# Attention: a step's last projection in bank 0 behind the transposes, turned blocks evicted by VectorE ahead of the denominator

### What is the reference?

```python
xn = layernorm(x)                                   # x: 4 x 2048 x 2048
nq, nkv = rmsnorm(xn @ w_cq), rmsnorm(xn @ w_ckv)   # 1536 and 512 wide
q = concat(nq @ w_dq_nope, rope(nq @ w_dq_rope))    # 16 heads, 128 + 64
k = concat(nkv @ w_dk_nope, rope(xn @ w_k_rope))
v = (nkv @ w_dv) / sqrt(2048)                       # 16 heads, 128
probs = softmax(where(causal, q @ k.T / sqrt(192), -inf))
s = (probs @ v) @ w_proj
g = silu(gelu(round(xn @ W1.T / 0.1) * 0.1) @ W2.T)
out = x + s * g
```

### Which lines change?

A step's last KV product, where it has two, is written to bank 0 instead of the ring and is issued after TR; so is the last key product that precedes the loops. The high and low halves of it follow at the end of the step on ScalarE and VectorE. VectorE copies all turned blocks, ahead of `denom`; ScalarE copies none, and from step 4 on takes the step's first KV product between its second and third exponential. PV waits for bank 0 to be read, and KV in bank 0 for the PV result before it.

```diff
--- before.py
+++ after.py
@@ -317,20 +317,29 @@
 
 
 
-    USES = [("kv", item[3]) for item in K0]
+
+    USES, KV_BANK0 = [("kv", item[3]) for item in K0], [K0[3][3]]
     for u in range(128):
-        USES += [("kv", item[3]) for item in kv_items(u // 8, u % 8)]
+        items = [("kv", item[3]) for item in kv_items(u // 8, u % 8)]
+        USES += items[:1]
         if u >= 2:
             USES += [("tr", (u - 2, x)) for x in range(len(turns(u - 2)))]
+        USES += items[1:]
+        KV_BANK0 += [n for _, n in items[-1:]]
     USES += [("tr", (126, x)) for x in range(4)] + [("tr", (127, x)) for x in range(4)]
     TURN0, n_turns = [], 0
     for u in range(128):
         TURN0.append(n_turns)
         n_turns += len(turns(u))
-    U_BANK, U_PREV, last_use = {}, {}, {}
-    for n, use in enumerate(USES):
-
-        bank = 1 + n % 3 if use[0] == "kv" or use[1][0] < 127 else 1 + use[1][1] % 2
+    U_BANK, U_PREV, last_use, n_ring = {}, {}, {}, 0
+    for use in USES:
+        if use[0] == "kv" and use[1] in KV_BANK0:
+            bank = 0
+        elif use[0] == "kv" or use[1][0] < 127:
+            bank, n_ring = 1 + n_ring % 3, n_ring + 1
+        else:
+
+            bank = 1 + use[1][1] % 2
         U_BANK[use], U_PREV[use] = bank, last_use.get(bank)
         last_use[bank] = use
 
@@ -886,6 +895,9 @@
             is_k, h, j, n = item
             e.wait_ge(wsub, J_KV + 2 * h + (1 if is_k else 2))
             use_free(e, ("kv", n))
+            if n in KV_BANK0 and n >= 12:
+
+                e.wait_ge(o_lo, 2 * h - 1 if not is_k else 2 * (h - 1))
             bk = banks[U_BANK[("kv", n)]]
             if is_k:
                 for kc in range(4):
@@ -939,7 +951,11 @@
                 n_turned = TURN0[8 * h + 4 * g + 4] if 8 * h + 4 * g + 4 < 128 else n_turns
                 e.wait_ge(te_hi, n_turned // 2)
                 e.wait_ge(te_lo, n_turned // 2)
-                e.wait_ge(kv_lo, 4 + 8 * h + 4)
+
+                if h + 1 < H:
+                    e.wait_ge(kv_lo, 8 * h + (16 if g else 12))
+                else:
+                    e.wait_ge(kv_lo, 4 + 8 * h + 4)
                 if 2 * h + g:
                     e.wait_ge(o_lo, 2 * h + g)
             for j in range(nk):
@@ -962,12 +978,14 @@
         for h in range(H):
             for i in range(8):
                 SC(h, i)
-                for item in kv_items(h, i):
+                for item in kv_items(h, i)[:1]:
                     KV(item)
                 for step in pv_steps(h, i):
                     PV(*step)
                 if 8 * h + i >= 2:
                     TR(8 * h + i - 2)
+                for item in kv_items(h, i)[1:]:
+                    KV(item)
         TR(126)
 
         def PJ(nt, kc, tt):
@@ -1300,9 +1318,8 @@
 
             pt_free(e, u)
             for x, (lo, b0, nb) in enumerate(turns(u)):
-                if lo:
-                    e.wait_ge(tr_mm, TURN0[u] + x + 1)
-                    e.tensor_copy(turned(u, x), loaded(u, x)).then_inc(te_lo, 1)
+                e.wait_ge(tr_mm, TURN0[u] + x + 1)
+                e.tensor_copy(turned(u, x), loaded(u, x)).then_inc(te_lo if lo else te_hi, 1)
 
         def o_low(h, g):
             i = 2 * h + g
@@ -1317,14 +1334,16 @@
                 row_max(u)
                 if u:
                     p_low(u - 1)
+                for item in kv_items(h, i)[:1]:
+                    kv_low(item)
+                if u >= 2:
+                    t_evict(u - 2)
                 denom(u)
-                for item in kv_items(h, i):
-                    kv_low(item)
                 for ph, g, half in pv_steps(h, i):
                     if half:
                         o_low(ph, g)
-                if u >= 2:
-                    t_evict(u - 2)
+                for item in kv_items(h, i)[1:]:
+                    kv_low(item)
         p_low(127)
         t_evict(126)
         t_evict(127)
@@ -1531,22 +1550,15 @@
             else:
                 e.activation(v_t(h, 0, 4 * j, 512), o, AF.Copy, scale=V_SCALE).then_inc(kv_hi, 1)
 
-        def exps(u):
+        def exps(u, c0, c1):
+
             e.wait_ge(nm_d, u + 1)
             if u >= 2:
                 e.wait_ge(p_lo, u - 1)
-            for ch in range(CH[u], CH[u + 1]):
+            for ch in range(CH[u] + c0, CH[u] + c1):
                 bank, w, k0, c0 = CHUNKS[ch]
                 e.activation(p_t(u, c0, w), banks[bank][:, 0:w], AF.Exp, bias=nm_t(u), scale=1.0,
                              accum_out=den_t(u, ch - CH[u])).then_inc(e_d, 1)
-
-        def t_evict(u):
-
-            pt_free(e, u)
-            for x, (lo, b0, nb) in enumerate(turns(u)):
-                if not lo:
-                    e.wait_ge(tr_mm, TURN0[u] + x + 1)
-                    e.activation(turned(u, x), loaded(u, x), AF.Copy).then_inc(te_hi, 1)
 
         def o_high(h, g):
             i = 2 * h + g
@@ -1559,16 +1571,16 @@
             kv_high(item)
         for h in range(H):
             for i in range(8):
-                exps(8 * h + i)
-                for item in kv_items(h, i):
+                exps(8 * h + i, 0, 2)
+                for item in kv_items(h, i)[:1]:
                     kv_high(item)
+                if i >= 4:
+                    exps(8 * h + i, 2, 4)
                 for ph, g, half in pv_steps(h, i):
                     if half:
                         o_high(ph, g)
-                if 8 * h + i >= 2:
-                    t_evict(8 * h + i - 2)
-        t_evict(126)
-        t_evict(127)
+                for item in kv_items(h, i)[1:]:
+                    kv_high(item)
         o_high(15, 1)
 
     with nc.Block() as block:
```

### What did one profiled run look like?

The page is one execution under the profiler, slowest core; times in us unless marked ns, Lnnn a source line. Parts: engine busy times, 40 slices in busy tenths (PEclk is TensorE's granted clock), DMA queues, the critical chain, the costliest instruction groups (busy, mean ns, idle before and its releaser), DMA issues.

```text
span 4128.4 us, 71379 instructions; the slowest of 8 cores (4117.7 to 4128.4 us)
## 1 busy us (share of the span) xinstructions
PE 3914.8 (95%) x27348; PEld 2454.9 (59%) x27348; DVE 1828.7 (44%) x3189; ACT 948.9 (23%) x1780; POOL 1176.3 (28%) x984
## 2 busy tenths in 40 slices
PE   7889999997999999989999999998989898989999
PEld 5775444444666666656666666566566656564444
DVE  4431026633444444434444444365655565663221
ACT  5331112211111111121111111244444444432000
POOL 2103345431111111111111111144544454554221
PEclk8999999998999999999999999999999999999999
DMA  5213336543444444465444444601111111124762
GB/s 168 71 45 75 77 83 173 118 112 66 82 82 82 82 82 82 82 159 100 81 82 82 82 82 82 169 24 35 30 35 29 35 29 35 29 51 117 194 153 82
DMA packets 134955, 346.81 MB, mean 84 GB/s; under 512 B 16480, under 2 KB 37216, under 8 KB 132448
## 3 DMA queue, kind: packets, MB, share of 16 engines
q0 software_dynamic: 72064, 196.12, 25.5%
q1 hardware_dynamic: 62560, 146.13, 11.7%
HBM read 454.38 MB, written 50.33 MB: 122 GB/s over the span
## 4 chain that ended last, share of the span: by engine, by line
PE 87%; issue 3%; DMA 3%; DVE 2%; POOL 2%; ACT 2%; SPq 0%; DVEq 0%; ACTq 0%; POOLq 0%
PE pb L873 10%; PE pb L874 10%; PE pb L838 9%; PE pb L839 9%; PE pb L724 9%; PE pb L726 9%; PE pb L725 9%; PE pb L933 3%; PE pb L977 2%; PE pb L978 2%; PE pb L979 2%; POOL heap L673 2%; PE pb L950 2%; PE pb L951 2%; PE pb L952 2%
## 5 line engine op out<-in xcount | busy, mean ns | idle before, releaser
L724 PE MATMUL pb<-heap 128*128 128x512 bf16 (+2 forms) x2880 | 817.9, 302 | 5.9 <-DVE heap L1129 2.3
L838 PE MATMUL pb<-heap 128*128 128x256 f16 x3584 | 790.5, 273 | 29.6 <-DVE heap L1215 13.3
L725 PE MATMUL pb<-heap 128*128 128x512 bf16 (+2 forms) x2880 | 817.4, 301 | 0.0
L726 PE MATMUL pb<-heap 128*128 128x512 bf16 (+2 forms) x2880 | 816.7, 301 | 0.0
L839 PE MATMUL pb<-heap 128*128 128x256 f16 x3584 | 790.4, 273 | 0.0
L873 PE MATMUL pb<-heap 128*128 128x512 f16 x2048 | 777.9, 380 | 7.3 <-DVE heap L1243 7.3
L874 PE MATMUL pb<-heap 128*128 128x512 f16 x2048 | 777.9, 380 | 0.0
L673 POOL TENSOR_SCALAR heap<-heap 128x256 bf16<-128x256 f32 (+7 forms) x128 | 406.9, 3179 | 560.4 <-PE pb L933 470.1
L1246 DVE TENSOR_TENSOR heap<-heap,pb 128x512 f32<-128x512 f32 x480 | 324.7, 686 | 362.8 <-PE pb L874 362.8
L633 POOL TENSOR_TENSOR heap<-heap 128x1024 f16<-128x1024 f32 x64 | 135.7, 2120 | 1113.2 <-ACT heap L1506 1113.2
L838 PEld LDWEIGHTS pb<-heap 128*128 128x128 f16 x3584 | 351.9, 98 | 79.2 <-issue 31.0
(11 more groups left out here) (136 smaller groups left out, 4771.5 us busy)
## 6 DMA issues: line engine op xcount, KB each, us to landing
heap<-w POOLq DMA_DIRECT2D x256, 512.0 KB, 9.3
heap<-wdq SPq DMA_DIRECT2D x48, 384.0 KB, 3.7
heap<-wpr SPq DMA_DIRECT2D x64, 256.0 KB, 3.4
heap<-xall SPq DMA_DIRECT2D x15, 1024.0 KB, 5.9
heap<-wcq SPq DMA_DIRECT2D x24, 512.0 KB, 4.7
heap<-xall SPq DMA_DIRECT2D x36, 256.0 KB, 9.5
heap<-wdq POOLq DMA_DIRECT2D x48, 192.0 KB, 4.6
qD<-heap POOLq DMA_DIRECT2D x32, 256.0 KB, 4.8
```

The source lines that it names most:

```text
L724: e.matmul(o, wh, xh, start=first, stop=False)
L725: e.matmul(o, wh, xl, start=False, stop=False)
L726: return e.matmul(o, wl, xh, start=False, stop=last)
L838: e.matmul(pp(i), w1_t(p, sl, j), tv(v, 0, j), start=(j == 0), stop=False)
```

### How fast was the old version?

| what | value |
|---|---|
| median of three runs (lowest, highest) | 4142.45 us (4129.05, 4689.14) |
| the profiled execution: its own time, its span | 4130.02 us, 4128.4 us |
| spans of the 8 cores | 4117.7 to 4128.4 us |
| TensorE matmul busy, whole span | 3914.8 us (95%) |
| VectorE, ScalarE, GpSimd busy, whole span | 1828.7, 948.9, 1176.3 us |
| 2900 to 3100 us (attention): TensorE busy | 182.78 of 200 us, granted clock 0.99 |
| the same stretch: VectorE, ScalarE, GpSimd busy | 121.42, 85.83, 95.28 us |
| chain of waits that ended last, whole span | TensorE 87%, issue 3%, DMA 3%, VectorE 2%, GpSimd 2%, ScalarE 2% |

### Did it help?

New time over old: 1.0303, so slower.

The changed kernel took 1.0303 times the time of the kernel before, with a 95% interval of 1.0258 to 1.0349. Behind this stand executions of 4267.07, 4272.0, 4267.69 and 4248.5 us, against 4142.45, 4129.05 and 4143.36 us before. Executions in which a whole die of the chip ran at a lower clock (up to 4784.93 us) are left out of every ratio and comparison here, which leaves the kernel with the denominator put back a single execution, of 4263.01 us, and of its profile cores 4 to 7.

A forecast was written before the change was run, and what follows sets the result against it. TensorE was taken to set attention's time. Steps 0, 1 and 6 summed to 1.0 - 0.5 + 2.5 = +3 us a head, 45 us in 15 heads, less hand-count overstatement: 4165 us, range 4108 to 4210.

The forecast's parts named there:

- waits at the transposes: Attention, 2700 to 3700 us: all that TensorE loses, 82.7 us in 14.5 heads, or 5.7 us a head.
- the wait for ScalarE's copy at step 7: Transposes in attention: the wait for ScalarE's copies (17.0 us in all) goes; the step before step 0 ends 1.3 us earlier.
- GpSimd's multiply for step 0: At a head's last step: GpSimd starts one copy and the denominator later, about 1 us; its multiply takes 5.4 us with p_low following.
- The wait it gave for step 6: Third turned block of step 6: TensorE waits 3.2 us in place of 1.1, as the key product's low half comes late.
- the sum of 3 us a head: Attention, each head: 1.0 - 0.5 + 2.5 = +3 us.
- step 0 longer by 1.0 us: Head's step 0: TensorE waits for GpSimd's chain with one product in front, makes the second afterwards; step 1 us longer.
- step 6 longer by 2.5 us: Head's step 6: denominator behind both copies comes some 2.9 us later, delaying the third turned block; step 2.5 us longer.
- step 1 shorter by 0.5 us: Head's step 1: gains 0.5 us, given without derivation.
- a product of 2.7 us that is made after the wait: Step 0: only one product (2.7 us) stands in front of the third turned block's wait; TensorE makes the second afterwards.
- The sum, 45 us: Attention: +3 us a head in 15 heads, less what the hand count overstates, giving near 4165 us.
- the denominator now stands behind VectorE's copies: VectorE in attention: denominator follows copies that follow the transposes, so GpSimd's multiply and the probabilities' low half come later.
- VectorE has room.: VectorE in attention: can take ScalarE's copies, 175 more at 552 ns, 96.5 us of a thousand.

### Why was the prediction wrong?

The change made the kernel slower by 3.0% (ratio 1.0303, 1.0258 to 1.0349), where 4165 us, slower by 0.6%, was forecast with a range up to 4210 us.

**Main cause.** A step's second key or value product was moved behind the transposes. TensorE then has one product instead of two ahead of them. A block of turned (transposed) probabilities is written to the same ring of three banks as the products, and the third block of a step needs the bank of that one product. The bank comes free when VectorE has written the product's low half. Ahead of that VectorE has the low half of the probabilities to write, for which it waits for GpSimd's multiply. The end of this chain hardly moved within the step (10.1 us after the first score matmul instead of 9.3 at step 0, 10.8 instead of 10.9 at step 6), so a product that had filled the time ahead of it now follows it. Twice a head TensorE stood still: 5.8 us instead of 2.8 at step 0, 3.7 us instead of 1.1 at step 6. With this move alone made to the kernel before, it took 4202 us (1.0172) and attention, the stage in question, 1223 us instead of 1150. With the move alone undone in the changed kernel, it took 4169 us (1.009), and attention 1184 us instead of 1270. With the whole change kept and only the low half of the probabilities moved behind VectorE's copies, it took 4181 us (1.0126), and attention 1201 us.

**What held.** The prediction said that waits at the transposes are all that TensorE loses in attention; that the wait for ScalarE's copy at step 7 would go (1.14 us became 0.14 us, the step 0.98 us shorter, against 1.3 forecast); and that steps 0 and 6 would lose, by this very chain. It put GpSimd's multiply for step 0 about 1 us later, and it was 1.1 us later. The wait it gave for step 6, counted, was near: 3.2 us, against 3.7 us measured.

**The step that failed: the sum of 3 us a head.** Measured were 7.0 us a head, 68.8 to 75.8 us. Its terms were step 0 longer by 1.0 us, which measured 3.6; step 6 longer by 2.5 us, 3.9; and step 1 shorter by 0.5 us, 0.2. Three things were missing from it.

The first is the clock, 2.7 us a head. The prediction let TensorE go on at full speed after a wait. It doesn't: behind the wait at step 6 matmuls of 512 columns started 0.43 us apart instead of 0.22 us, with the granted clock at 0.50 (1.2 GHz), and what runs there is the very product that was moved behind. Attention spent 147 us at the lower level instead of 44 us. The page "TensorE: Matmul & The Clock Gate" of the Trainium skill says, under "HAM oscillation — how this bites in real kernels", that a matmul stretch behind each long wait starts at half clock and pays again every time. This trace agrees: in the microsecond behind the wait the clock was at 0.50 after 30 of the 32 waits of over 3.3 us on core 5. With the waits filled with matmuls that nobody reads, a head took 73.1 us, and attention 1230 us instead of 1270 us.

The second is order of work, 1.3 us a head, and it lies at step 0: with the waits filled, step 6 was 2.7 us longer than before, near the forecast 2.5, but step 0 was 2.4 us longer, where 1.0 was forecast. The prediction itself named a product of 2.7 us that is made after the wait, and a wait that ends about 1 us later. A term of 1.0 us leaves no room for that product, and the prediction doesn't say how it came to it. Step 7, which ended 1.0 us sooner, has no term in the sum and makes up for a part. Taking the second product out of the ring gained little there: before, its low half ended only 0.6 us after the first one's, and TensorE didn't wait for it.

The third is the last head. The sum went over 15 heads, and the last one lost 18 us. A single wait there took 9.90 us, where the longest at the transposes from the last step on had been 1.14 us: VectorE, which now makes all copies, writes the last unit's low half ahead of the copies of the unit before. The sum, 45 us, was then cut to about 23 us over the median of the kernel before, for what the hand count might overstate; it understated.

**The order named as the culprit.** The prediction opened its loss with "the denominator now stands behind VectorE's copies". It does come later, but with the denominator alone put back ahead, attention took 1283 us, no less than the 1270 us of the changed kernel, and both long waits stayed. What the late denominator costs by itself, on the kernel before, wasn't measured.

**"VectorE has room."** By busy share it has: 600 of 1000 us. In order of work it hasn't. With ScalarE's copies given to VectorE and nothing else changed the kernel took 4157 us (1.0077), and attention 24 us more than before. 15 of these lie in the last head, with a wait of 8.8 us behind the low half named above, and most of the rest at step 7. All pieces but the move cost 34 us of attention together, the move alone 73 us, and the whole change 120 us. The 13 us beyond the sum come mostly at step 6, where the later multiply pushes the chain back; how this divides between VectorE's copies, the denominator and ScalarE's split exponentials wasn't tried.

**What stays open.** Attention explains 120 of the 137 us between the two profiled executions. The rest stems from cores 0 and 1, which began attention at 2698 and 2693 us, the other six at 2667 to 2678 us (before, all between 2667 and 2679 us). Core 0 was at a granted clock of 0.81 between 250 and 350 us, long before any code that the change touches. The other executions of the changed kernel don't tie this to the change: in the one of 4248.5 us no core stands out (4235.3 to 4247.0 us), and its slowest core took 119 us more than the slowest of the kernel before. In the one of 4272.0 us cores 0 and 1 were the longest again, in the one of 4267.69 us cores 2 and 3. What makes a pair of cores late isn't known.

### What carries over to other kernels?

Moving work from ahead of a wait to behind it shortens nothing if the wait is for a chain on other engines: it uncovers the wait. Before taking a product out of a ring of buffers, ask which later user takes its buffer and what the engine that frees it has to do first. Price a wait of several microseconds on TensorE not by its length alone but with the work right behind it at half clock, here nearly half as much again (83 us of idleness, 37 us of clock). When an engine takes over work, read its program to the last iteration: a low half that stood ahead of the last copies made TensorE wait 9.9 us here, though the engine that writes it was busy for 60% of the time.

### What did the runs show of the hardware?

The lower clock comes with short waits too, and less surely. Before, core 5 had 16 waits of 2.7 to 4.2 us in attention, all but two under 3.2 us; in the microsecond behind them the granted clock was 0.50 seven times and 1.00 six times, and attention spent 44 us at the lower level. In the changed kernel it was 0.50 after 30 of 32 waits, all over 3.3 us. With two waits of 2.7 and 2.9 us a head (the kernel with the low half of the probabilities moved) attention spent 109 us at the lower level. Useless matmuls in the waits took 40 us off attention.

VectorE's write of the low half over 1536 columns took 2.64 us in the changed kernel, longer than that over 2048 columns (2.35 us). GpSimd ran two subtractions beside it, 3.77 us together; by the trace's records the first took 1.14 us and the second 2.66 us. With the write moved away from them it took 1.81 us, and the two subtractions 2.26 us together:

```profile
3217.51 2.26 POOL L273 TENSOR_TENSOR heap<-heap 128x512 bf16<-128x512 f32 x2
```

The page "SBUF — State Buffer" of the Trainium skill says, under "SBUF: two separate sides", that a VectorE instruction with two inputs from SBUF and a GpSimd instruction that reads SBUF exclude each other for a whole instruction. The numbers nearly agree: the first subtraction began at 3115.00 and VectorE's write at 3115.13; one after the other, 1.13, 1.81 and 1.13 us would end at 3119.07, and the second subtraction ended at 3118.77, 0.3 us sooner.
